# Routing tail of an attention and expert layer: banks of its own, biases loaded earlier, and further products on TensorE

## The edit

In the tail, the logits, places and transposed tokens go to PSUM banks that attention has left. The deviation of a piece is computed in the step of its variance, between the second and the third scatter; the negated maximum is computed on VectorE, not on GpSimd; and the largest logits are looked for after the variance. The two bias tables are loaded during the tail, and one is transposed there. After the gate logits of each step past the 35th, TensorE does three products of 512 columns in full precision, whose results nobody reads; six such products stand ahead of the first expert. The diff, cut to its core, with little context:

```diff
@@ -682,6 +686,16 @@
+        def logits_bank(r):
+            return R_BANK if r.s + LAG + 1 <= TOTAL + 1 else A_BANK
+        def places_bank(r):
+            return R_BANK if r.s + LAG + 2 <= TOTAL + 1 else A_BANK + 1
+        def normal_bank(r):
+            return T_BANK if r.s + LAG + 1 <= TOTAL + 3 else B_BANK
...
@@ -733,6 +747,11 @@
                     store(a.back(LAG + 2))
+                if a.s == TOTAL + 1:
+                    sp.dma_start(b1_rows[:], b1.rearrange("e (c p) -> (e c) p", p=P).rearrange("(g q) p -> q g p", q=P)).then_inc(b1_in, 16)
+                if a.s == TOTAL + 3:
+                    sp.wait_ge(b_psum, NB * TOTAL)
+                    sp.dma_start(b2p, bias_d[:, 0:E].rearrange("i e c -> i (e c)")).then_inc(b2_in, 16)
...
@@ -783,32 +802,29 @@
                 wait(pool, xn_ready, r.s - 2)
                 pool.tensor_tensor(rstd[:, r.u % 2:r.u % 2 + 1], base[:, r.u % 2:r.u % 2 + 1], power[:], ALU.pow).then_inc(rstd_ready, 1)
-            def negate(r):
-                pool.wait_ge(top_ready, r.s)
-                wait(pool, exp_ready, r.s - 2)
-                pool.tensor_scalar(neg_top[:, r.u % 2:r.u % 2 + 1], top[:, r.u % 2, 0:1], -1.0, None, ALU.mult).then_inc(neg_ready, 1)
-
-
-            def scatter(r):
-                wait_apart(pool, row_ready, r.s, passed)
-                for k in range(TOPK):
-                    pool.indirect_dma_start(out=tab_d, out_offset=bass.IndirectOffsetOnAxis(ap=slot[:, r.u, k:k + 1], axis=0),
-                                            in_=row[:, r.s - 1, k, :], in_offset=None, bounds_check=CAP * E - 1,
-                                            oob_is_err=False).then_inc(table_out[r.u], 16)
+            def scatter(r, k):
+                if k == 0:
+                    wait_apart(pool, row_ready, r.s, passed)
+                pool.indirect_dma_start(out=tab_d, out_offset=bass.IndirectOffsetOnAxis(ap=slot[:, r.u, k:k + 1], axis=0),
+                                        in_=row[:, r.s - 1, k, :], in_offset=None, bounds_check=CAP * E - 1,
+                                        oob_is_err=False).then_inc(table_out[r.u], 16)
             def step(a):
                 m, b, o = a.back(1), a.back(2), a.back(3)
                 r = [a.back(LAG + k) for k in range(DEPTH)]
-                if r[2].exists:
-                    negate(r[2])
                 if m.exists:
                     split_maxima(m)
-                if r[1].exists:
+                if r[1].exists and a.back(3).exists:
                     deviation(r[1])
                 if b.exists:
                     mask(b, 0)
                 if r[2].exists:
-                    scatter(r[2])
+                    scatter(r[2], 0)
+                    scatter(r[2], 1)
+                if r[0].exists and not b.exists:
+                    deviation(r[0])
+                if r[2].exists:
+                    scatter(r[2], 2)
                 if b.exists:
                     mask(b, 1)
                 if o.exists:
...
@@ -950,27 +966,36 @@
                 pe.wait_ge(xn_ready, r.s)
                 wait(pe, mT_ready, min(m.s, TOTAL))
-                wait(pe, yT_ready, min(r.s + 1, TOTAL))
+                if normal_bank(r) == T_BANK:
+                    wait(pe, yT_ready, min(r.s + 1, TOTAL))
+                else:
+                    pe.wait_ge(b_exp, NB * TOTAL)
                 wait(pe, xnT_ready, r.s - 1)
                 for c in range(KC):
-                    mm = pe.transpose(ps[:, T_BANK, c * P:(c + 1) * P], xn[:, r.u % 2, c * P:(c + 1) * P], ident[:])
+                    mm = pe.transpose(ps[:, normal_bank(r), c * P:(c + 1) * P], xn[:, r.u % 2, c * P:(c + 1) * P], ident[:])
                 mm.then_inc(xnT_psum, 1)
             def gate_logits(r):
                 pe.wait_ge(xnT_ready, r.s)
-                wait(pe, x1_ready, min(r.s + 1, TOTAL))
-                wait(pe, place_read, r.s - 1)
-                pe.matmul(ps[:, R_BANK, 0:E], one[:], gb_sb[:], start=True, stop=False)
+                if logits_bank(r) == R_BANK:
+                    wait(pe, x1_ready, min(r.s + 1, TOTAL))
+                    wait(pe, place_read, r.s - 1)
+                else:
+                    pe.wait_ge(a_max, NA * TOTAL)
+                    wait(pe, top_ready, r.s - 1)
+                pe.matmul(ps[:, logits_bank(r), 0:E], one[:], gb_sb[:], start=True, stop=False)
                 for c in range(KC):
-                    mm = pe.matmul(ps[:, R_BANK, 0:E], xnT[:, r.u % 2, c, :], gw_sb[:, c, :], start=False, stop=(c == KC - 1))
+                    mm = pe.matmul(ps[:, logits_bank(r), 0:E], xnT[:, r.u % 2, c, :], gw_sb[:, c, :], start=False, stop=(c == KC - 1))
                 mm.then_inc(lg_psum, 1)
             def places(r):
                 pe.wait_ge(hot_ready, r.s)
                 wait(pe, place_read, r.s - 1)
-                pe.matmul(ps[:, R_BANK, 0:E], before[:], chosen[:, r.u, :], start=True, stop=False)
-                pe.matmul(ps[:, R_BANK, 0:E], ones[:], sofar[:, r.u, :], start=False, stop=True).then_inc(place_psum, 1)
+                if places_bank(r) != R_BANK:
+                    pe.wait_ge(a_max, NA * TOTAL)
+                pe.matmul(ps[:, places_bank(r), 0:E], before[:], chosen[:, r.u, :], start=True, stop=False)
+                pe.matmul(ps[:, places_bank(r), 0:E], ones[:], sofar[:, r.u, :], start=False, stop=True).then_inc(place_psum, 1)
             def step(a):
                 m, b, o = a.back(1), a.back(2), a.back(3)
...
@@ -984,6 +1009,8 @@
                         outputs(o, 3)
+                    if k == 1 and a.s == TOTAL + 3:
+                        biases_by_unit()
...
@@ -998,12 +1025,28 @@
                         outputs_by_token(o)
                     if k == 7 and r[1].exists:
                         normal_by_channel(r[1], m)
+                    if k == 9 and b.exists:
+                        outputs(b, 0)
                     if k == 9 and r[1].exists:
                         gate_logits(r[1])
-                    if k == 9 and b.exists:
-                        outputs(b, 0)
+                        if a.s > TOTAL + 3:
+                            extra_products(3)
                     if k == 11 and b.exists:
                         outputs(b, 1)
+
+            def extra_products(count):
+
+                pe.wait_ge(oT_read, TOTAL)
+                for i in range(count):
+                    pe.matmul(ps[:, O_BANK, :], ident[:], tri[:], start=True, stop=True)
+
+            def biases_by_unit():
+
+                pe.wait_ge(b1_in, 16)
+                pe.wait_ge(b_exp, NB * TOTAL)
+                for g in range(E * FC // P):
+                    mm = pe.transpose(ps[:, B_BANK + 1, g * P:(g + 1) * P], b1_rows[:, g, :], ident[:])
+                mm.then_inc(b1_psum, 1)
             pe.wait_ge(route_in, 16 * 4)
             pe.wait_ge(consts, 1)
...
@@ -1075,6 +1118,9 @@
                         copy_y(r[0])
+                    if k == 4 and a.s == TOTAL + 3:
+                        act.wait_ge(b1_psum, 1)
+                        act.copy(b1T[:], ps[:, B_BANK + 1, :])
...
@@ -1166,10 +1212,15 @@
                 dve.wait_ge(place_psum, r.s)
-                dve.tensor_tensor(picked[:], hot[:, r.u], ps[:, R_BANK, 0:E].rearrange("p (o e) -> p o e", o=1).to_broadcast([P, TOPK, E]),
+                dve.tensor_tensor(picked[:], hot[:, r.u], ps[:, places_bank(r), 0:E].rearrange("p (o e) -> p o e", o=1).to_broadcast([P, TOPK, E]),
                 dve.reciprocal(einv[:], esum[:, r.u % 2:r.u % 2 + 1])
+            def negate(r):
+                wait(dve, exp_ready, r.s - 2)
+                dve.tensor_scalar(neg_top[:, r.u % 2:r.u % 2 + 1], top[:, r.u % 2, 0:1], -1.0, None, ALU.mult).then_inc(neg_ready, 1)
...
@@ -1222,25 +1273,27 @@
                     if k == 9 and r[0].exists:
                         between()
                         dve.bn_stats(stats[:], x1[:, (r[0].s - 1) % 3])
-                    if k == 9 and r[1].exists:
+                    if k == 10 and a.exists and r[1].exists:
                         largest(r[1])
-                between()
                 if r[0].exists:
+                    between()
                     dve.bn_aggr(mv[:, r[0].u % 2], stats[:])
-                if r[1].exists:
-                    largest_index(r[1])
-                if r[0].exists or r[1].exists:
                     dve.drain()
-                if r[0].exists:
                     variance(r[0])
                 if r[1].exists:
+                    if not a.exists:
+                        largest(r[1])
+                    dve.drain()
+                    negate(r[1])
+                    largest_index(r[1])
+                    dve.drain()
                     compare(r[1])
             dve.wait_ge(consts, 1)
             unrolled(TOTAL, EXTRA, step)
-def experts(nc, ps, ident, w1, b1, w2, xn_d, tab_d, bias_d, out, w1_sb, w2_sb, w_in):
+def experts(nc, ps, ident, w1, w2, xn_d, tab_d, out, w1_sb, w2_sb, w_in, b1_rows, b1T, b2p, b2_in):
```

(42 more changed lines are left out.)

## What the kernel has to compute

```python
def _L0_xattn_ref(x, cross_input, Wk, ..., bp):          # B=8, T=512, C=256, H=16 heads of 16
    att = where(causal, einsum('bhqd,bhkd->bhqk', q, k) * scale, -inf)
    y = softmax(att) @ v + softmax(einsum('bhqd,bhkd->bhqk', qc, kc) * scale) @ vc
    return y @ Wp + bp

def _L0_ffn_ref(x, gate_w, gate_b, w1, b1, w2, b2):       # E=64 experts, C=128 places each, K=3, 256 -> 1024 -> 256
    logits = xf @ gate_w + gate_b
    top_l, top_i = jax.lax.top_k(logits, K)
    gates = jax.nn.softmax(top_l, axis=-1)
    pos = (jnp.cumsum(oh, axis=0) * oh).sum(-1) - 1       # place of the token in its expert
    buf = jnp.zeros((E, C, D), x.dtype).at[fe, pos].set(xf[tok], mode='drop')
    h = jax.nn.gelu(jnp.einsum('ecd,edh->ech', buf, w1) + b1[:, None, :], approximate=False)
    y = jnp.einsum('ech,ehd->ecd', h, w2) + b2[:, None, :]
    rows = y[fe, jnp.minimum(pos, C - 1)] * (fg * valid.astype(x.dtype))[:, None]
    return jnp.zeros_like(xf).at[tok].add(rows)

x = x + _L0_xattn_ref(_layernorm(x), ctx_512, ...)
x = x + _L0_ffn_ref(_layernorm(x), ...)
```

## The kernel as it stood

| | before |
|---|---|
| median of three runs | 1172.28 us (1166.16 to 1172.53) |
| the profiled execution, its own time | 1165.46 us |
| span of the profile | 1163.7 us |
| TensorE busy | 1047.4 us, 90% |
| VectorE, ScalarE, GpSimd busy | 763.3, 733.7, 567.1 us |
| first transfer issued in the experts' block | 689.25 us from the span's start |
| first TensorE matmul in the experts' block | 696.08 us |
| busy TensorE from 780 to 1130 us | 348.68 of 350 us, granted clock 1.00 |

### One profiled run, no edit

The page is one execution under the profiler, slowest core; times in us unless marked ns, Lnnn a source line. Parts: engine busy times, 40 slices in busy tenths (PEclk is TensorE's granted clock), DMA queues, the critical chain, the costliest instruction groups (busy, mean ns, idle before and its releaser), DMA issues. The chain is left out here.

```text
span 1163.7 us, 25357 instructions
## 1 busy us (share of the span) xinstructions
PE 1047.4 (90%) x8340; PEld 780.9 (67%) x8340; DVE 763.3 (66%) x1796; ACT 733.7 (63%) x1500; POOL 567.1 (49%) x675
## 2 busy tenths in 40 slices
PE   4888779899999999999999629999999999999996
PEld 3677534445454445555554419999999999999996
DVE  4777466668777887777774526666666666656663
ACT  3776506556666656666667218777777777777773
POOL 2677512335555555555555543456555454435442
PEclk9999959999999999999999559999999999999999
DMA  5689957788878887888867115999999999999992
GB/s 173 185 260 223 287 137 100 102 110 113 130 110 127 116 123 117 125 116 120 116 142 268 60 42 174 338 334 337 334 335 332 332 332 329 335 319 336 330 336 57
DMA packets 212639, 241.30 MB, mean 207 GB/s; under 512 B 53006, under 2 KB 187613, under 8 KB 212547
## 3 DMA queue, kind: packets, MB, share of 16 engines
q1 hardware_dynamic: 195810, 222.05, 74.5%
q0 software_dynamic: 15552, 17.30, 7.9%
q10 hardware_dynamic: 1188, 0.85, 0.2%
HBM read 197.70 MB, written 41.68 MB: 206 GB/s over the span
## 5 line engine op out<-in xcount | busy, mean ns | idle before, releaser
L1032 ACT ACTIVATE pt<-ps 128x512 f32<-128x512 f32 (+1 forms) x352 | 194.3, 566 | 178.6 <-PE ps L896 177.2
L1307 POOL DMA_INDIRECT out_rows<-yg,tab x64 | 145.4, 2271 | 221.6 <-DMA out_rows<-yg,tab 194.8
L1341 PE MATMUL ps<-xgT,w_sb 128*128 128x128 f32 x2048 | 240.9, 276 | 0.0
L1341 PEld LDWEIGHTS ps<-xgT,w_sb 128*128 128x128 f32 x2048 | 235.3, 193 | 0.2
L1098 DVE CUSTOM_DVE_ANT_0 masked_scores<-ps,tri 128x384 bf16<-128x384 f32 (+1 forms) x256 | 153.5, 620 | 58.3 <-PE ps L851 57.7
L1425 DVE TENSOR_TENSOR w_lo<-w_sb,w_hi 128x2048 fp32r<-128x2048 f32 x64 | 146.7, 2292 | 60.0 <-ACT w_hi L1390 60.0
L1390 ACT CAST w_hi<-w_sb 128x2048 fp32r<-128x2048 f32 x64 | 121.5, 1898 | 88.1 <-PE ps L1358 87.9
L851 PE MATMUL ps<-qk 96*128 96x384 bf16 (+3 forms) x512 | 144.4, 315 | 22.7 <-DVE negm L1098 10.1
L768 POOL TENSOR_SCALAR_AFFINE_SELECT pt<-pt 128x512 f32<-128x512 f32 x128 | 82.9, 648 | 154.0 <-ACT pt L1032 153.9
L1395 ACT ACTIVATE hT<-ps,b1T 128x128 f32<-128x128 f32 x512 | 146.4, 369 | 11.7 <-PE ps L1341 6.6
L1356 PE MATMUL ps<-w_hi,h_hi 128*128 128x256 f32 x512 | 151.3, 296 | 0.0
(11 more groups left out here) (157 smaller groups left out, 1789.6 us busy)
## 6 DMA issues: line engine op xcount, KB each, us to landing
w_sb<-in_L_ffn_w SPq DMA_DIRECT2D x128, 1024.0 KB, 7.7
qk_parts<-parts SPq DMA_DIRECT2D x96, 192.0 KB, 4.3
qk<-qk_parts SPq DMA_DIRECT2D x32, 576.0 KB, 6.3
qk<-qk_parts SPq DMA_DIRECT2D x96, 128.0 KB, 6.9
qk<-qk_parts SPq DMA_DIRECT2D x96, 64.0 KB, 7.2
x_sb<-in_x SPq DMA_DIRECT2D x8, 512.0 KB, 5.2
v_rows<-va SPq DMA_DIRECT2D x8, 512.0 KB, 4.6
vs<-v_rows SPq DMA_DIRECT2D x32, 128.0 KB, 8.0
```

The lines of the kernel that those rows point to most:

```text
L1032: act.activation(dst, src, ACT.Exp).then_inc(b_exp, 1)
L1307: pool.indirect_dma_start(out=out, out_offset=bass.IndirectOffsetOnAxis(ap=tab[:, a.s - 1, 0:1].bitcast(U32), axis=0), in_=yg[:, a.u], in_ ...
L1341: mm = pe.matmul(ps[:, 2 + 2 * (a.u % 2) + n // 4, (n % 4) * P:(n % 4 + 1) * P], w1_sb[:, a.u, c, n * P:(n + 1) * P], xgT[:, a.u % 2, c, : ...
```

## Timing with the edit

Run time stayed within half a per cent, up by 0.49%.

The kernel became half a per cent slower: 1176.34 us median of 20 runs, against 1170.58 us of the kernel before in as many, a ratio of 1.0049 with a 95% interval of 1.0026 to 1.0072. Three of the 20 runs after lie in a slower state (1190.7 us and more), and the ratio is worked out without such runs. The profiled execution has a span of 1168.8 us against 1163.7. A piece's slots (the row `slot<-place`) are written once per step, so they cut the trace into stages.

A forecast was written before the change was run, and what follows sets the result against it. A loop over all engines was taken to pace the tail, between stretches TensorE fills. Terms +2, +4, -1, -1, -3 summed near zero; time put at 1170 us, as the median before lay above the profiled time; range 1161 to 1179.

The forecast's parts named there:

- The step that failed: Whole kernel: the change acts between two stretches TensorE fills, so only the tail and experts' start, some 50 us, can move.
- The sum of head outputs on GpSimd: Tail, GpSimd: the sum stands behind a deviation and a third scatter, about 2 us later; counted as +2.
- The first step with products: Tail: the first extended step begins before the clock is back and loses 3 to 5 us; counted as +4.
- Later steps: Tail at full clock: faster projection and logits pay for the products; about 7 us per step, some 1 us saved over three.
- The rival by which the clock stays low: Tail: products do not bring the clock back; four steps of about 11.5 us, about 1188 us; slower by over 1%: 0.10.
- The negation on VectorE at the end: End of the tail, where ScalarE waited for GpSimd: negation on VectorE saves about 1 us.
- The experts: Experts' start: bias transfer wait goes; first tokens transposed no earlier, but at full clock; 2 to 3 us saved.

## Review

### Why the prediction was only half right

The forecast was no change, at 1170 us, with a chance of 0.80 for within 1%. The time, 1176.34 us, lies in the range and within 1%, but the kernel became slower: the ratio of 1.0049 stands clear of one, where the forecast had put the time 2 us under the median it had. That it lies in the range is luck in part: a loss of 8.7 us that the forecast did not have was offset by terms that came out some 6 us better than forecast.

**The step that failed** was the first: that the change "can only shorten or lengthen the tail and the start of the experts". The new order at the end of VectorE's step, and the negation moved to it, are not limited to the tail. They run in every attention step that carries routing, and there the main cause of the loss lies: variance, negation, index and comparison now stand behind one another with three drains where there was one. The comparison of a piece begins 0.95 us after the statistics instead of 0.53. In a run with the two further drains but the negation left on GpSimd it began 0.89 us after them, and 0.33 of these 0.36 us more stood right behind the two drains. The sum of chosen experts is 0.42 us later, TensorE waits 0.28 us for it in each step, and the step takes 15.38 us instead of 15.03. Over the 22 steps from piece 1 to piece 23, a few of which lost more, that is 8.7 us. With the old order put back in the attention steps alone, these took 15.03 us and the kernel 0.9995 of the time before (0.9967 to 1.0024). With the new end of VectorE's step put alone into the kernel before, the steps took 15.39 us and the kernel 1.0076 (1.0044 to 1.0107). TensorE's new order of logits and outputs is not part of it: with the old one put back the steps stayed at 15.39 us. Of the 0.35 us, 0.28 is a wait that the profile names; the rest lies in smaller shifts that were not traced.

**The sum of head outputs on GpSimd**, now behind a deviation and a third scatter, was forecast to come 2 us later. It began 6.34 us after the slots of piece 26 instead of 4.66, so 1.7 us later, and that step took 9.03 us instead of 7.48: 1.6 us.

**The first step with products** was to lose 3 to 5 us at half clock. It took 10.18 us with them and 7.29 without: 2.9 us, just under the forecast.

**Later steps** were to take about 7 us at full clock, with 1 us saved over three of them. There are four, and they won 4.5 us over the kernel without the products: three of them took 6.03 to 6.25 us against 7.28 to 7.64, and the last 4.32 against 5.07. This term was mis-sized. The three products took 2.79 us at full clock. They still held up the next places: VectorE waited 0.65 to 1.00 us for these, and without products TensorE had waited 1.5 to 1.9 us for VectorE instead. TensorE's operations behind them took about half as long (the projection 1.13 us instead of 2.07), and that outweighed it. The rival by which the clock stays low, at about 1188 us, did not come: the granted clock was 0.50 from 655 to 665 us and 1.00 from there to 690 us, with the products running through.

**The negation on VectorE at the end** was to save 1 us. Without the products the last step took 5.07 us instead of 6.19, and from the sum of chosen experts to the slots it took 1.64 us instead of 2.83: 1.1 to 1.2 us.

**The experts** were to gain 2 to 3 us. The first matmul of the second layer came 16.28 us after the table's load instead of 18.40: 2.1 us. The whole part is 3.9 us shorter in the profiles, 1.3 us of which is a single wait for gathered tokens that only the execution before has. Two further traces with the old experts' block took 472.76 and 473.19 us and two with the new one 470.70 and 471.25, so 2 us is the safer figure. Moving the bias loads is what frees the first tokens: without any products they are transposed 5.67 us after the table's load, with the six products only after 7.40 us, hardly before the 7.74 of the kernel before. The products give most of that back for a full clock, and come out 0.8 us ahead at the second layer (16.28 against 17.08 us without them).

So tail and experts together gained 4.9 us in the traces, where the terms added up to a loss of 1, and the attention lost 8.7. The remaining 1.3 us of the span lie ahead of piece 1, a stretch that takes 269.30 to 275.42 us over all the traces here. Whether the 4 to 5 us of the traces are there in the times stays open: the run with the old order put back in the attention steps allows 3.8 us less or 2.8 us more than the kernel before.

### What to carry to other kernels

When a loop serves both a full and a thinned-out phase, price an edit meant for the thin one in the full one first: 0.35 us in each of 22 steps outweighed all that was won in the tail. On an engine whose results another engine consumes in the next step, count the drains between the last input and that result. To find such a loss, take a row that occurs once per step and subtract its times in both traces: the stage in which the differences grow is the one to look at.

### What the runs showed of the hardware

An explicit drain on VectorE is not free where short operations would overlap. After the aggregation of 0.17 us the next operation started 0.09 us after the aggregation's own start without a drain between (445.54 to 445.63), and 0.25 us after it with one (451.35 to 451.60). After the variance of 0.15 us it was 0.07 us without (446.00 to 446.07) and 0.25 with one (451.60 to 451.85). So a drain cost 0.16 to 0.18 us here. The Trainium skill (VectorE: DVE Perf Modes, section "The DRAIN you can't avoid") says that the next operation does not start until the pipe is empty, and then that a next operation which is not held back starts earlier. The rows without an explicit drain show the second case: the next operation starts 0.08 us before the end of the one ahead of it.

TensorE at half clock came back to full clock while it did products that feed nothing: granted clock 0.50 (1.2 GHz) from 655 to 665 us, 1.00 (2.4 GHz) from 665 to 690 us, and the same projection took 2.07 and 1.13 us. Without the products the granted clock was 0.50 in every 5 us from 655 to 695 us, and most of the tail's steps stayed at 7.3 us. The Trainium skill (TensorE: Matmul & The Clock Gate, "Part 1: The HAM clock gate") has these two levels and lets activity choose between them, and the trace agrees.
